# A quantized feed-forward stage: chunk quantization moved ahead of the superstrips, next tile's load moved ahead of the output addition

### What does this kernel compute?

```python
def activation_quant(x):
    scale = 127.0 / jnp.clip(jnp.max(jnp.abs(x), axis=-1, keepdims=True), EPS_Q, None)
    return jnp.clip(jnp.round(x * scale), -128, 127) / scale
def bitlinear(x, norm_w, w):            # w_q: ternary weights
    x_norm = rmsnorm(x, norm_w)
    x_q = activation_quant(x_norm)
    return jnp.einsum('bsd,hd->bsh', x_q, w_q)
...
x = _layernorm(x + attn(x))             # gated convolution by FFT, not touched here
h = bitlinear(x, norm1_w, w1)           # 1024 -> 4096
h = act_scale * jnp.square(jax.nn.relu(h)) + act_bias
y = bitlinear(h, norm2_w, w2)           # 4096 -> 1024
x = _layernorm(x + y)
```

### What does the change do?

Within a turn, `emit_chunkSV(t-1, k)` is emitted before superstrip k-1 where it stood behind it; the order of superstrips and `emit_chunkT` among themselves stays. `emit_stageF(t+1)` is emitted before the output addition of tile t-1 where it stood behind it, and `xp` has three buffers where it had two.

```diff
--- before.py
+++ after.py
@@ -260,7 +260,7 @@
             ("mu1", "m21", "rs1", "nmr1", "mu2", "m22", "rs2", "nmr2",
              "ssq", "amx1", "m1", "k1", "ss2", "amx2", "m2", "k2",
              "mu3", "m23", "rs3", "nmr3", "tmpa", "tmpb", "tmpc")}
-    xp_t = [A(f"xp{i}", [128, D], BF16) for i in range(2)]
+    xp_t = [A(f"xp{i}", [128, D], BF16) for i in range(3)]
     out_t = A("outb", [128, D], F32)
 
     ar.push()
@@ -926,7 +926,7 @@
     Sst = {}
 
     def emit_stageF(t):
-        xpb = t % 2
+        xpb = t % 3
         d = {"xpb": xpb}
         tok_xpl = sch.op("sync", (lambda t, xpb: lambda e: e.dma_start(
             out=xp_t[xpb][:], in_=sc_xp[t * TILE:(t + 1) * TILE, :]))(t, xpb),
@@ -1071,19 +1071,26 @@
         tok_sc = [None] * 4
         tq2s = {}
         tmm2_last = None
-        for k in range(5):
-            if t < NT and 1 <= k:
+        for k in range(4):
+            if t >= 1:
+                tq2s[k] = emit_chunkSV(t - 1, k)
+            if t < NT and k >= 1:
                 th2_tok = emit_superstrip(t, k - 1)
                 tok_sc[k - 1] = emit_stat_chunk(t, k - 1, th2_tok)
-            if t >= 1 and k < 4:
-                tq2s[k] = emit_chunkSV(t - 1, k)
-            if t >= 1 and 1 <= k:
+            if t >= 1 and k >= 1:
                 tmm2_last = emit_chunkT(t - 1, k - 1, tq2s[k - 1])
         if t < NT:
+            th2_tok = emit_superstrip(t, 3)
+            tok_sc[3] = emit_stat_chunk(t, 3, th2_tok)
+        if t >= 1:
+            tmm2_last = emit_chunkT(t - 1, 3, tq2s[3])
+        if t < NT:
             Sst[t] = emit_stats(t, tok_sc)
+        if t + 1 < NT:
+            Fst[t + 1] = emit_stageF(t + 1)
         if t >= 1:
             tp_ = t - 1
-            pxpb = tp_ % 2
+            pxpb = tp_ % 3
             ev3 = sch.op("vector", (lambda tp_, pxpb: lambda e:
                 e.scalar_tensor_tensor(out_t[:], ps["yc1"][:],
                                        stat["k2"][:, tp_:tp_ + 1],
@@ -1091,8 +1098,6 @@
                 (tmm2_last, Sst[tp_]["tk2"], F("outb")), "V")
             setfree("yc1", ev3)
             free[f"xp{pxpb}"] = ev3
-        if t + 1 < NT:
-            Fst[t + 1] = emit_stageF(t + 1)
         if t >= 1:
             tp_ = t - 1
             tmu3 = sch.op("vector", (lambda tp_: lambda e: e.reduce_sum(
```

### What did one profiled run look like?

One profiled execution on the slowest core, in us unless ns is written; L12 is line 12 of the kernel. 1 busy time (PEld: TensorE's weight loads), 2 busy tenths in 40 slices (PEclk: granted clock), 3 DMA queues, 4 the chain that ended last, 5 costly groups with the idle time before them and its releaser, 6 DMA issues.

```text
span 3353.8 us, 19612 instructions; the slowest of 8 cores (3336.5 to 3353.8 us)
## 1 busy us (share of the span) xinstructions
PE 1489.0 (44%) x4270; PEld 439.8 (13%) x4270; DVE 1522.3 (45%) x1611; ACT 786.8 (23%) x1164; POOL 71.2 (2%) x128
## 2 busy tenths in 40 slices
PE   1666667666666100000444345444554345444453
PEld 0122222121222000000111111111111111111111
DVE  2223343434444345540354555545555545545555
ACT  0011111111110000000343433433333333433342
POOL 0000000000000111000000000000000000000000
PEclk9877777787877555555666666666666666666665
DMA  4400000000000367788000000000000000000000
GB/s 81 150 13 0 19 10 19 10 19 10 19 10 7 119 189 226 253 254 170 6 13 22 22 15 21 22 22 20 16 21 21 22 15 23 20 22 20 15 22 25
DMA packets 203438, 166.45 MB, mean 50 GB/s; under 512 B 173625, under 2 KB 178490, under 8 KB 199227
## 3 DMA queue, kind: packets, MB, share of 16 engines
q1 hardware_dynamic: 186716, 82.34, 9.7%
q0 software_dynamic: 16608, 82.85, 8.1%
HBM read 100.09 MB, written 29.36 MB: 39 GB/s over the span
## 4 chain that ended last, share of the span: by engine, by line
DVE 29%; PEldq 15%; SPq 15%; DMA 13%; issue 13%; ACT 9%; PEld 4%; DVEq 1%; ACTq 1%; POOLq 0%
PEldq L175 15%; SPq L1009 8%; DMA wqf<-w 7%; DVE g2s L882 6%; DVE Pb L656 5%; SPq L955 3%; DMA xq2Tc<-xq2o 2%; ACT d2s L875 2%; SPq L837 1%; DVE wqb L804 1%; DVE f2s L872 1%; SPq L830 1%; DVE st_mu L510 1%; DVE xq2o L888 1%; DVE wsum L769 1%
## 5 line engine op out<-in xcount | busy, mean ns | idle before, releaser
L1018 PE MATMUL yc<-wq2T,xq2Tc 128*128 128x512 bf16 x1024 | 471.8, 565 | 490.1 <-DMA xq2Tc<-xq2o 484.1
L980 PE MATMUL pj<-wq1T,xq1T 128*128 128x512 bf16 x1024 | 316.2, 439 | 451.2 <-DMA xq1T<-xq 387.2
L882 DVE SCALAR_TENSOR_TENSOR g2s<-d2s,g2s 128x1024 bf16<-128x1024 bf16 x288 | 352.9, 1225 | 34.6 <-issue 0.6
L1038 DVE TENSOR_TENSOR t2f<-t2f,nw2r 128x1024 f32<-128x1024 f32 x64 | 78.4, 1225 | 370.7 <-ACTq L175 370.7
L1018 PEld LDWEIGHTS yc<-wq2T,xq2Tc 128*128 128x128 bf16 x1024 | 120.3, 122 | 831.3 <-issue 830.0
L980 PEld LDWEIGHTS pj<-wq1T,xq1T 128*128 128x128 bf16 x1024 | 98.7, 105 | 679.8 <-issue 615.5
L989 ACT ACTIVATE r1s<-pj,st_k 128x1024 f32<-128x1024 f32 x64 | 71.3, 1114 | 484.2 <-PEq L175 484.2
L934 ACT ACTIVATE t<-xp 128x1024 f32<-128x1024 bf16 x16 | 16.9, 1056 | 580.1 <-PEq L175 475.7
L598 PE MATMUL pj<-Wg,xnT 128*128 128x512 bf16 x288 | 112.3, 560 | 73.1 <-DVEq L175 73.1
L598 PE MATMUL yc<-Wg,xnT 128*128 128x512 bf16 x576 | 136.7, 380 | 2.9
L665 PE MATMUL pj<-Pb,s_winv 128*128 128x512 bf16 x198 | 98.2, 564 | 84.9 <-DVEq L175 84.9
(11 more groups left out here) (181 smaller groups left out, 1980.6 us busy)
## 6 DMA issues: line engine op xcount, KB each, us to landing
wqf<-w POOLq DMA_DIRECT2D x64, 512.0 KB, 4.1
wqf<-w POOLq DMA_DIRECT2D x16, 2048.0 KB, 11.4
wf<-W_in SPq DMA_DIRECT2D x8, 1536.0 KB, 6.6
xr<-x_own POOLq DMA_DIRECT2D x16, 512.0 KB, 4.1
sc_wq<-wqb SPq DMA_DIRECT2D x32, 256.0 KB, 2.0
sc_wq<-wqb SPq DMA_DIRECT2D x8, 1024.0 KB, 5.0
xq2Tc<-xq2o SPq DMA_TRANSPOSE x512, 2.3
out<-outb SPq DMA_DIRECT2D x16, 512.0 KB, 2.7
```

The lines of the kernel that those rows point to most:

```text
L882: tn = sch.op("vector", (lambda lv: lambda e: e.scalar_tensor_tensor(gbuf[:, 0:width], dbuf[:, 0:width], 0.5 + lv, gbuf[:, 0:width], OP.is ...
L980: (lambda ss, dc, h: lambda e: e.matmul(pshalf("pj", h), xq1T[:, dc * 128:(dc + 1) * 128], wq1T[dc][:, ss * 1024 + h * 512: ss * 1024 + (h ...
L1018: (lambda k, q, oc, kb: lambda e: e.matmul(pshalf("yc1", oc), xq2Tc[kb][:, q * 128:(q + 1) * 128], wq2Tc[k * 8 + q][:, oc * 512:(oc + 1) * ...
```

### How fast was the old version?

| | us |
|---|---|
| median of 3 runs | 3360.02 (3357.89 to 3360.88) |
| the profiled execution, its own time | 3355.29 |
| its span on the slowest core | 3353.8 |
| TensorE matmuls busy in it | 1489.0 (44%) |
| VectorE busy in it | 1522.3 (45%) |
| ScalarE busy in it | 786.8 (23%) |

### What did the forecast say?

No engine is full; a loop of waits, 106.2 us per token tile, bounds the stage. About 18.5 us saved a turn in 14 turns plus some 16 in the last give 275 us less: 3085 us, range 3045 to 3150.

### Did it help?

Run time went down by 8.3%.

| | before | after |
|---|---|---|
| median of 8 runs, us | 3359.94 (3356.28 to 3367.0) | 3079.83 (3076.67 to 3086.89) |
| the profiled execution, its own time, us | 3355.29 | 3079.75 |
| its span on the slowest core, us | 3353.8 | 3078.2 |
| TensorE matmuls busy, us | 1489.0 (44%) | 1399.7 (45%) |
| VectorE busy, us | 1522.3 (45%) | 1522.2 (49%) |

The ratio of after to before is 0.9167, 95% interval 0.9157 to 0.9177. VectorE and ScalarE do the same work to within 0.1 us; what went on these two engines is waiting.

A forecast was written before the change was run, and what follows sets the result against it.

The forecast's parts named there:

- The loop: The stage the change touches: no engine full, time a loop of waits, one turn of 106.2 us per token tile.
- a ring: In that stage: chunk quantization behind the next superstrip's relu, which waits for TensorE, that superstrip behind the previous chunk's transposes.
- The chunks, 64.8 to 48 us: Four sets of xq2Tc transposes per turn: quantization ahead shortens their span from 64.8 to 48 us, saving about 16.5.
- The steps from chunk to chunk: Within a turn: chunk 1 follows after 10.7 us, chunk 2 after 14, chunk 3 after 13.5, then 10 us of transposes.
- The one reason that was wrong: Chunk 2's quantization waits for chunk 0's transposes, since xq2o has two buffers: a 14 us step.
- The early load: Next tile's load goes out with the last transposes, not 6.35 us later; 3 of those 6 us counted.
- The sum: All savings: about 18.5 us a turn in 14 turns and some 16 us in the last with superstrips, 275 us.
- The two ends: First turn, counted at about 18.5 us saved like the others, and last turn with superstrips, some 16; final drain stays.
- The other side: Quantization waiting for transposes blocks the relu, pushing TensorE back: 6 us a turn lost, about 3445 us; slower: 0.03.

### Why was the prediction right?

The forecast was 275 us less, 3085 us; measured were 280 us less, 3079.83. A turn of the loop (one token tile, from its transposes into `xq1T` to the next tile's) went from 107.17 to 88.65 us. The main cause of the gain is the place of the chunk's quantization in ScalarE's queue. Before, the quantization of a chunk was emitted behind the relu of the next superstrip, and that relu waited for TensorE, 431.3 us in all over 14 turns; with the quantization emitted ahead of it, and nothing else changed, the wait was 143.7 us and the kernel took 3116.18 us in place of 3347.62 on the chip of the experiments. These are 231 of the 279 us that the whole change brings there by its ratio.

**The loop.** The prediction read a ring: a chunk's transposes, TensorE's matmuls on them, the next superstrip on TensorE behind those, its relu on ScalarE, and only then a later chunk's quantization. The data of that later chunk had been ready since the turn before; what held it was the order of emission. The Trainium skill states that the ScalarE and VectorE queues are strictly first in, first out (Perfetto Trace Analysis, section "Tensor Engine Instruction (MATMUL, LD_WEIGHTS)"); the runs agree: with ScalarE's old order a chunk's cast went out 0.54 us behind the superstrip's last operation, whose relu had waited 11.31 us for TensorE. When VectorE's statistics alone were put behind the quantization and ScalarE's order was kept, the kernel took 3324.81 us in place of 3347.62; moving the quantization ahead in ScalarE's queue as well made it 3116.18. The queue that mattered was ScalarE's.

**The chunks, 64.8 to 48 us.** The forecast for the span of the four sets of chunk transposes was 48 us; it measured 48.5 us as the mean of 13 turns, from 65.3 us before. The steps from chunk to chunk were 10.7, 14 and 13.5 us by the forecast. By the ends of VectorE's last operations on each chunk they are 10.8, 13.6 and 13.9 us in a turn of the changed kernel read row by row.

**The one reason that was wrong.** The prediction had chunk 2 wait for chunk 0's transposes to give back its `xq2o` buffer. With a third `xq2o` buffer on top of the change the kernel took 0.916 of the time before, against 0.9167 with two. What sets the step is VectorE's own queue: chunk 1's last operation, then the two statistics operations (1.23 and 1.22 us) and chunk 2 with 0.20 us of idle time, 10.8 plus 2.7 us in the same turn. That the size came out right was luck: the buffer would have been free at nearly the same moment, with ScalarE's cast starting at 2332.26 us, right behind the release, and ending 1.45 us before VectorE took it up at 2334.86 us. For chunk 3 the prediction named one superstrip's work on ScalarE and its statistics; in that turn ScalarE's cast is done at 2346.57 us, and VectorE, behind the statistics, takes it up at 2348.43.

**The early load.** The forecast let the next tile's load go out with the last transposes, some 6 us earlier, counted 3 us of it because the last superstrip's statistics would still hold ScalarE, and took off 1.3 us because chunk 0 then starts behind the output addition. Against the kernel before this is what was measured, reason included: ScalarE starts on the next tile 6.2 us behind the last transposes in place of 9.5 (means of 13 turns), 3.25 us earlier, and in the turn read row by row 0.16 us behind the end of its part of the statistics; the first chunk's transposes start 1.56 us later. As a price of the early load by itself 1.7 us are too small. With the new chunk order alone ScalarE started on the next tile 10.6 us behind the last transposes, 1.2 us later than before, because the addition, ahead of the load, then stood behind the last superstrip's statistics; the prediction had put that at nothing. On top of that order the early load brings 3.2 us a turn (91.81 to 88.65), about 48 us in all. Alone, in the old order, it brought 70.6 us.

**The sum.** 18.5 us a turn was forecast, 18.52 us measured over 13 turns. The forecast's sum takes 16.8 us for the span (64.8 less 48); with the 16.5 that it gives in words it would be 18.2. The two ends were off in opposite ways: the first turn saved 27.6 us (18.5 forecast), and all that follows the last transposes into `xq1T` 11.8 us (16 forecast). There the transposes' span did fall by 16.5 us, but the first chunk's transposes started 1.6 us later and the drain behind the last of them, forecast to stay, took 3.1 us longer (84.2 to 87.3 us): it stands behind the last superstrip's statistics, and that superstrip's relu starts 2.9 us before the last of these transposes has been issued where it started 6.1 us before.

**The other side.** The fear was that a quantization that waits for transposes would hold up the relu behind it and with it `pj` and TensorE. It doesn't show: the relu's wait for TensorE fell, the order of superstrips and chunk matmuls on TensorE is the one of before, and removing ScalarE's wait for the buffer changed nothing.

**What is left of the ring.** Of the relu's wait in the changed kernel 106 of 132 us in 13 turns lie at the last superstrip, 6.7 to 9.0 us a turn. In the turn read row by row the chain of waits runs from chunk 2's transposes through TensorE's matmuls on them and the last superstrip's matmuls to that relu at 2365.82 us, and through its statistics to the next tile at 2376.02; chunk 3's transposes, though inside the 48 us, no longer lie on it. What was not tried is the other cut through the ring, TensorE's superstrip ahead of the previous chunk's matmuls.

### What carries over to other kernels?

Where no engine is full, look for the in-order queue in which ready work stands behind work that waits for another engine; in a software pipeline the fix is the order of emission, and the trace gives the size before anything is built: walk the new order with the measured durations, one queue at a time, and take the latest of the queue and the data at each step. When a step has two candidates that come within a few microseconds of each other, as a buffer's release and an engine's own queue did here, a right sum doesn't show that the named one is the cause. Two parts that both shorten the same ring need not add up: alone they brought 231 and 71 us, together 279. And once the ring is cut in one place, ask what ends last now: here it is TensorE's last superstrip, and no longer the last chunk's transposes.

### What did the runs show of the hardware beyond that?

TensorE's granted clock, as a share of full speed and averaged over 13 turns, rose from 0.64 to 0.69 as its idle time in them shrank from 752 to 586 us, which the prediction did not reckon with. The columns below are stretch, length, busy us of TensorE, its weight loads, VectorE, ScalarE and GpSimd (instructions), granted clock, DMA share and GB/s; 13 turns before:

```profile
1794.27:3187.48 1393.21, 641.17 (x1664) 177.80 (x1664) 738.63 (x807) 538.13 (x716) 0.00 (x0) 0.64 0.09 20
```

and after:

```profile
1771.27:2923.70 1152.43, 566.31 (x1664) 170.18 (x1664) 738.60 (x806) 538.23 (x715) 0.00 (x0) 0.69 0.10 24
```

The same 1664 recorded matmuls took 641.17 us before and 566.31 us after, while VectorE and ScalarE took the same. Only part of these matmuls lies on the ring, and what the clock gave back to the time was not measured by itself: of the 240.8 us by which these turns shrank it can be at most about the 74.9 us by which the matmuls' busy time fell (an estimate).
